# Two layers of a graph network: the orders of ScalarE and VectorE within a step, and a pair's radial features on 128 rows

## What was changed

In layer one:

- ScalarE does the gates of a pair behind `scale_pre` (`ev`), no longer ahead of `node_h`.
- VectorE's order is changed: `messages` is split into `products` and `messages`, `residual` and `scales` come earlier, and the edge shift (now `edge_h`) comes last.
- The edge shift is one subtraction over both tiles; its maximum with zero is done by ScalarE in the copy `hT`.
- The radial features of a pair stand on 128 rows (tile 0 on rows 0 to 63, tile 1 on 64 to 127), so that the second product has 64 rows for each tile. Their sums lie in bank 0 of `out_ps`, beside the rows. The second bias is added by a product of its own, in bf16 parts.

In layer two the two loads of a pair's base go to the two halves of `ev`, and their sum is written to `xo`. Setup makes the bias parts with six more small transfers.

```diff
+BESIDE = 4
 # setup
+                for j in range(PAIR):
+                    sp.dma_start(b2_parts[j * HALF + g:j * HALF + g + 1, :], b_parts[:, g, :]).then_inc(s_stack, 16)
-        hid_ps = xw_ps[:, :, xw:xw + P]
+        hid_ps = out_ps[:, 0, 2 * SW:2 * SW + P]
 # layer two's loads (SP)
-                    hold(sp, stored[t.slot], t.uses * per_store)
-                    sp.dma_start(xo[0:NT, t.slot, :, 0:D], rows_of(node_rows, t)).then_inc(xn_in[t.slot], 16)
-                    sp.dma_start(xn[0:NT, t.slot, :, 0:D], rows_of(sources[:, D:2 * D], t)).then_inc(xn_in[t.slot], 16)
+                    hold(sp, base_added, t.freed_m(RING))
+                    sp.dma_start(ev[0:NT, t.slot, :, 0, :], rows_of(node_rows, t)).then_inc(xn_in[t.slot], 16)
+                    sp.dma_start(ev[0:NT, t.slot, :, 1, :], rows_of(sources[:, D:2 * D], t)).then_inc(xn_in[t.slot], 16)
 # VectorE
+            def edge_h(t):
                 dve.wait_ge(mv_ready, t.n + 1)
                 hold(dve, hT_done, t.freed(2))
-                for j in range(b):
-                    ins = dve.tensor_scalar(he[:, t.half, :, j, :], in_parts(xg[:, t.slot, j, :]), mv[:, t.half, 0, j, 0:1], 0.0,
-                                            ALU.subtract, ALU.max)
-                ins.then_inc(he_ready, 1)
+                parts = "p j (c m) -> p c j m"
+                mean = mv[:, t.half, 0, 0:b, 0:1].unsqueeze(1).to_broadcast([P, PARTS_X, b, HALF])
+                dve.tensor_tensor(he[:, t.half, :, 0:b, :], xg[:, t.slot, 0:b, :].rearrange(parts, c=PARTS_X), mean,
+                                  ALU.subtract).then_inc(he_ready, 1)
...
                     gated_vectors(t)
                 if (t := T(7)) and first:
                     scales2(t)
+                if (t := T(2)) and first:
+                    residual(t)
                 if t := T(6):
                     new_rows(t)
-                    if first:
-                        stats2(t)
+                if t := T(3):
+                    products(t)
+                if (t := T(1)) and first:
+                    scales(t)
+                if (t := T(6)) and first:
+                    stats2(t)
+                if (t := T(0)) and first:
+                    stats(t)
+                if (t := T(6)) and first:
+                    means2(t)
+                if (t := T(0)) and first:
+                    means(t)
                 if t := T(3):
                     messages(t)
-                if (t := T(6)) and first:
-                    means2(t)
-                if (t := T(1)) and first:
-                    scales(t)
-                if (t := T(0)) and first:
-                    stats(t)
-                if t := T(3):
                     one_hot(t)
                 if (t := T(0)) and first:
-                    means(t)
-                if (t := T(2)) and first:
-                    residual(t)
+                    edge_h(t)
 # ScalarE
+                if first:
+                    act.activation(hid[:, t.half, 0, :], hid_ps, ACT.Silu).then_inc(hid_ready, 1)
...
-                act.copy(hT[:, t.slot, 0:HE + NT], near_ps)
+                act.activation(hT[:, t.slot, 0:HE + NT], near_ps, ACT.Relu)
...
-                if t := T(5):
-                    gates(t)
                 if (t := T(1)) and first:
                     node_h(t)
                 if (t := T(PRE)) and first:
                     scale_pre(t)
+                if t := T(5):
+                    gates(t)
 # TensorE, radial
-                if first:
-                    hold(pe, scaled_ready, t.freed(1))
                 hold(pe, hid_ready, t.freed(1))
+                if first:
+                    hold(pe, gated_ready, t.m if t.serial else t.n - BESIDE + 1)
                 for j in range(t.tiles):
+                    if first:
+                        ins = pe.matmul(hid_ps, fc1[:, j * HALF:j * HALF + P], ee_all[0:krad, t.slot, j, :], start=j == 0, stop=j == t.tiles - 1)
 # TensorE, edges
+                    for j in range(t.tiles):
+                        r = tile_rows(j)
+                        pe.matmul(w_ps[:, j, D:D + WN], one_rows[r, :], b2_parts[r, :], start=True, stop=False)
                 for j in range(t.tiles):
-                    ins = pe.matmul(w_ps[:, j, D:D + WN] if first else w_ps[:, j, :], hid[0:khid, t.half, j, :], w["fc2_"][:, :], start=True, stop=True)
+                    if first:
+                        r = tile_rows(j)
+                        ins = pe.matmul(w_ps[:, j, D:D + WN], hid[r, t.half, 0, :], w["fc2_"][r, :], start=False, stop=True)
 # TensorE, outputs
+                if first:
+                    pe.wait_ge(hid_ready, t.n + 1 if t.serial else min(t.n + BESIDE, NB))
```

More of the change, by code:

```diff
@@ L147, in build @@
         fc1_parts = sb("fc1_parts", [PARTS * PARTS * nf + PARTS, wts["fc1_0"].shape[1]], BF16)
+        one_rows = sb("one_rows", [P, P], BF16)
+        b2_parts = sb("b2_parts", [P, WN], BF16)
         S1 = RING + 1
@@ L207, in setup @@
     ident, iota_n, neghalf, zeros = v["ident"], v["iota_n"], v["neghalf"], v["zeros"]
-    xn, ee_sb, hid = v["xn"], v["ee_sb"], v["hid"]
+    xn, ee_sb, b2_parts = v["xn"], v["ee_sb"], v["b2_parts"]
     dst_rows, dst_next, row_last, sd = v["dst_rows"], v["dst_next"], v["row_last"], v["sd"]
@@ L255, in setup @@
     w_parts = sb("w_parts", [nf + 1, PARTS, wts["fc1_0"].shape[1]], BF16)
+    b_parts = sb("b_parts", [1, PARTS, WN], BF16)
     s_raw = sem("s_raw")
@@ L315, in _ @@
             sp.wait_ge(s_parts, 16)
-            sp.wait_ge(s_stack, 16 * (PARTS * PARTS + PARTS))
+            sp.wait_ge(s_stack, 16 * (PARTS * PARTS + PARTS + PARTS * PAIR))
         @block.scalar
@@ L336, in _ @@
             pool.memset(ee_sb[:, :, :, :], 1.0)
-            pool.memset(hid[:, :, :, :], 1.0)
+            pool.memset(v["one_rows"][:, :], 1.0)
             pool.memset(dflt[:, 0:2], 0)
@@ L399, in _ @@
             link(ins)
-            w1 = w["fc1_0"]
+            dve.memset(b2_parts[:, :], 0.0)
+            w1, w2 = w["fc1_0"], w["b2_0"]
+            link(dve.tensor_scalar(w2[:, W_VV:W_SS], w2[:, W_VV:W_SS], float(r3), None, ALU.mult))
             for g in range(PARTS):
-                ins = dve.tensor_copy(w_parts[:, g, :], w1[:, :])
+                dve.tensor_copy(w_parts[:, g, :], w1[:, :])
+                ins = dve.tensor_copy(b_parts[:, g, :], w2[:, :])
                 if g < PARTS - 1:
                     link(ins)
-                    link(dve.tensor_tensor(w1[:, :], w1[:, :], w_parts[:, g, :], ALU.subtract))
+                    dve.tensor_tensor(w1[:, :], w1[:, :], w_parts[:, g, :], ALU.subtract)
+                    link(dve.tensor_tensor(w2[:, :], w2[:, :], b_parts[:, g, :], ALU.subtract))
             ins.then_inc(s_wparts, 1)
@@ L494, in one_layer @@
     hidden = 64 if first else 100
-    khid = hidden + (1 if first else 0)
+    one_rows, b2_parts = v["one_rows"], v["b2_parts"]
     S1 = RING + 1
@@ L656, in chunk @@
                 sp.reg_add(edge, edge, P)
-                dst = xn if first else xo
-                sp.dma_start(dst[0:NT, t.slot, 0, 0:D], node_rows[bass.ds(tile * NT, NT), :]).then_inc(xn_in[t.slot], 16)
+                dst = xn[0:NT, t.slot, 0, 0:D] if first else ev[0:NT, t.slot, 0, 0, :]
+                sp.dma_start(dst, node_rows[bass.ds(tile * NT, NT), :]).then_inc(xn_in[t.slot], 16)
                 if not first:
-                    sp.dma_start(xn[0:NT, t.slot, 0, 0:D], sources[bass.ds(tile * NT, NT), D:2 * D]).then_inc(xn_in[t.slot], 16)
+                    sp.dma_start(ev[0:NT, t.slot, 0, 1, :], sources[bass.ds(tile * NT, NT), D:2 * D]).then_inc(xn_in[t.slot], 16)
             def finish(t, record, f):
@@ L744, in means @@
                 ins.then_inc(mv_ready, 1)
+            def edge_h(t):
+                b = t.tiles
                 dve.wait_ge(mv_ready, t.n + 1)
                 hold(dve, hT_done, t.freed(2))
-                for j in range(b):
-                    ins = dve.tensor_scalar(he[:, t.half, :, j, :], in_parts(xg[:, t.slot, j, :]), mv[:, t.half, 0, j, 0:1], 0.0,
-                                            ALU.subtract, ALU.max)
-                ins.then_inc(he_ready, 1)
+                parts = "p j (c m) -> p c j m"
+                mean = mv[:, t.half, 0, 0:b, 0:1].unsqueeze(1).to_broadcast([P, PARTS_X, b, HALF])
+                dve.tensor_tensor(he[:, t.half, :, 0:b, :], xg[:, t.slot, 0:b, :].rearrange(parts, c=PARTS_X), mean,
+                                  ALU.subtract).then_inc(he_ready, 1)
             def residual(t):
@@ L765, in add_base @@
                 dve.wait_ge(xn_in[t.slot], (t.uses + 1) * 32)
-                o = xo[0:NT, t.slot, 0:b, 0:D]
-                dve.tensor_tensor(o, o, xn[0:NT, t.slot, 0:b, 0:D], ALU.add).then_inc(base_added, 1)
+                if not t.serial:
+                    hold(dve, stored[t.slot], t.uses * per_store)
+                dve.tensor_tensor(xo[0:NT, t.slot, 0:b, 0:D], ev[0:NT, t.slot, 0:b, 0, :], ev[0:NT, t.slot, 0:b, 1, :],
```

(43 more changed lines are left out.)

## The computation

```python
h = jnp.maximum(_layernorm(x), 0.0)
# layer one, on h
xs, xv = s @ W1_s / 8, einsum(v, W1_v) / sqrt(32)
w = silu(edge_embed @ fc_w1 + fc_b1) @ fc_w2 + fc_b2      # 8 -> 64 -> 192 per edge
msg = concat(w_ss*xs[src]*sh0, w_vv*(xv[src].sh1)/sqrt(3), w_sv*xs[src]*sh1, w_vs*xv[src]*sh0)
agg = segment_sum(msg, dst, N) / sqrt(AVG_DEG)
out = agg @ W2 / sqrt(96) + h @ Wsc
feats = concat(silu(out_s[:, :64]), out_v * silu(out_s[:, 64:96]))
x = x + h + feats
# layer two, on layernorm and relu of the new x: the same shape of work with relu in the
# radial network (10 -> 100 -> 192), no gates; its result is x_out
```

## The kernel as it stood

| | value |
|---|---|
| time before | 2771.37 us |
| the profiled execution, its span | 2767.18 us, 2765.4 us |
| busy: PE, DVE, ACT, POOL | 2554.5 (92%), 2435.7 (88%), 1947.9 (70%), 1677.2 (61%) us |
| layer one, one pair (start of the gates L988 at 1001.73 and 1008.50) | 6.77 us |
| layer two, one pair (start of L1109 at 2204.17 and 2207.66) | 3.49 us |
| edge shift L748, DVE, 128x192, two a pair | 408 ns each |
| residual L759, DVE tensor_tensor, 128x384, one a pair | 549 ns |
| radial activation L937, ACT, 64x256 in layer one | 377 ns |

### Its profile

How to read it: one execution, slowest core, us unless ns; L and a number is a source line. 1 busy time by engine, 2 the same in 40 slices (tenths; PEclk the granted TensorE clock), 3 DMA queues, 4 the chain that set the end, 5 groups by cost and what they waited for, 6 DMA issues and landing times. The chain is left out here.

```text
span 2765.4 us, 92004 instructions
## 1 busy us (share of the span) xinstructions
PE 2554.5 (92%) x26822; PEld 2422.1 (88%) x26822; DVE 2435.7 (88%) x10400; ACT 1947.9 (70%) x5020; POOL 1677.2 (61%) x2035
## 2 busy tenths in 40 slices
PE   0699999999999999999999999939999999999997
PEld 0588888888888888888888888829999999999996
DVE  6599999999999999999999999719999999999996
ACT  1488888888888888888888888814444444444442
POOL 3566666666666666666666666416666666666662
PEclk9999999999999999999999999959999999999998
DMA  5244444444444444444444444216666666666663
GB/s 140 58 110 109 109 108 107 110 111 107 106 111 110 109 107 109 110 110 108 108 107 108 113 107 108 80 38 163 164 169 169 167 162 166 164 163 167 162 164 85
DMA packets 563858, 337.70 MB, mean 122 GB/s; under 512 B 220621, under 2 KB 545776, under 8 KB 563233
## 3 DMA queue, kind: packets, MB, share of 16 engines
q1 hardware_dynamic: 462125, 216.05, 30.9%
q0 software_dynamic: 48736, 83.76, 12.1%
q10 hardware_dynamic: 52500, 32.01, 4.1%
HBM read 199.51 MB, written 132.08 MB: 120 GB/s over the span
## 5 line engine op out<-in xcount | busy, mean ns | idle before, releaser
L679 POOL DMA_INDIRECT xg<-sources,win x501 | 539.6, 1077 | 370.2 <-DMA ee_sb<-in_ee 164.4
L679 POOL DMA_INDIRECT xg<-in_x,win x501 | 552.0, 1102 | 165.1 <-issue 153.6
L1133 PE MATMUL out_ps<-w_out,aggT 128*100 128x64 f32 (+2 forms) x6012 | 620.5, 253 | 1.1 <-ACT aggT L979 1.1
L1133 PEld LDWEIGHTS out_ps<-w_out,aggT 128*100 128x100 f32 x6012 | 593.3, 168 | 2.9 <-ACT aggT L979 2.9
L1121 PE MATMUL agg_ps<-sel,msg 128*128 128x100 f32 x4512 | 580.1, 279 | 4.6 <-DVE msg L824 4.4
L1121 PEld LDWEIGHTS agg_ps<-sel,msg 128*128 128x128 f32 x4512 | 537.4, 193 | 6.1 <-DVE msg L824 5.9
L1109 PE MATMUL xw_ps<-w_fc,hid 65*128 65x192 f32 (+1 forms) x2004 | 453.2, 349 | 1.4 <-ACT hid L937 1.4
L1109 PEld LDWEIGHTS xw_ps<-w_fc,hid 65*128 65x128 f32 (+1 forms) x2004 | 316.8, 191 | 12.8 <-ACT hid L937 2.4
L979 ACT COPY aggT<-agg_ps 128x600 f32<-128x600 f32 x377 | 247.7, 657 | 112.2 <-PE agg_ps L1121 92.4
L937 ACT ACTIVATE hid<-xw_ps 64x256 f32<-64x256 f32 (+1 forms) x502 | 193.1, 385 | 148.9 <-PE xw_ps L1092 148.8
L945 ACT ACTIVATE hn<-xn,nmr,rs 128x192 f32<-128x192 f32 x501 | 243.9, 536 | 57.3 <-DVE nmr L774 57.2
(11 more groups left out here) (148 smaller groups left out, 5587.9 us busy)
## 6 DMA issues: line engine op xcount, KB each, us to landing
sources<-ev SPq DMA_DIRECT2D x250, 250.0 KB
xn<-in_x SPq DMA_DIRECT2D x250, 125.0 KB
xmid<-xo SPq DMA_DIRECT2D x250, 125.0 KB
xo<-xmid SPq DMA_DIRECT2D x250, 125.0 KB
xn<-sources SPq DMA_DIRECT2D x250, 125.0 KB
out<-xo ACTq DMA_DIRECT2D x250, 125.0 KB
win<-edge_rec SPq DMA_DIRECT2D x1002, 3.5 KB
ee_sb<-ee_parts SPq DMA_DIRECT2D x501, 18.0 KB
```

The costliest lines, as they stand in the source:

```text
L679: pool.indirect_dma_start(out=xg[:, t.slot, j, 0:D], out_offset=None, in_=edge_rows, in_offset=bass.IndirectOffsetOnAxis(ap=win[:, t.slot, ...
L1133: ins = pe.matmul(rows[0:NT, j, c0:c1], aggT[:, t.half, j, k, :], w[f"out{k}_"][:, :], start=fresh, stop=True, skip_group_check=not fresh)
```

## On the chip

Run time went down by 5.4%.

The changed kernel takes 2620.62 us (median of 8 runs, 2617.80 to 2626.05) against 2769.88 us: 0.9461 of the time, interval 0.9451 to 0.9472, 149.3 us less.

What follows compares the result with a forecast made beforehand. The prediction took a loop between TensorE and ScalarE to set layer one's step. 250 pairs times 0.36 us is 90 us, less 2 us of setup, from 2771.4: 2683 us, with 2650 to 2730.

Steps and rivals of the forecast that it cites:

- the loop that the forecast named: Layer one: a loop between TensorE and ScalarE sets the step, 6.77 us for a pair of tiles.
- the transposition starts 0.36 us earlier: Layer one, TensorE's second transposition: with the gates behind `ev` it starts at 1010.45 against 1010.81.
- `ev` itself: Layer one, ScalarE: `hn` ends near 1009.15, `ev` follows near 1009.24, right behind its sums, and ends near 1010.17.
- TensorE's second radial product: Layer one: 0.92 us becomes 0.5 over two halves of the rows, plus 0.1 for bias; TensorE free near 1010.3.
- The other side: Layer one: VectorE's gating another microsecond late makes the step 7.0 us, the time about 2825 us; slower given 0.08.
- Layer two and setup: Layer two unchanged, TensorE being busy 500 of 500 us; setup's added small transfers cost some 2 us.

## Afterwards

### Why the prediction was wrong

The forecast was 2683 us with 2650 to 2730; measured were 2620.6. The direction and the loop that the forecast named were right; the size was not, and a second loop was left out.

**Main cause.** Two edits together make nearly all of the gain: ScalarE does the gates behind its scaling `ev` of the prepared node products, and the sums of the radial product leave the accumulator bank of the edge products. The kernel before with these two alone took 2638.4 us against 2773.9 beside it, 135 of the 149 us; with the rest of the change added, but the radial features still on 64 partitions, it was about the same (2636.5 us), and the features on 128 rows brought the last 16 us. The gates moved alone gave 2772.7 us, nothing; the changed kernel with the gates put back took 2728.5 us, with the radial sums put back 2686.4 us. The move of the sums alone, in the kernel before, was not tried. Each opens one of two loops through ScalarE and TensorE that were equally long, 6.77 us in the kernel before and with the gates moved alone: sums, rows, gates, the node scaling `hn`, `ev`, transposition; and sums, edge products, ScalarE's scaled copies of them, radial product. In the kernel before both stand closed in one pair: the transposition starts 0.28 us after `ev` ends, and the radial product 0.10 us after the scaled copies end. The 6.77 us were left as they were when only the first loop was opened.

**Step that failed: "the transposition starts 0.36 us earlier", taken as all that a pair gains.** The forecast let ScalarE's `ev` come earlier, with it TensorE's second transposition, which waits for `ev`, and held everything behind at its old length. Two terms of that sum were wrong. From the start of the products for `ev` to the transposition the kernel before took 2.53 us, forecast were 2.17, measured 2.05: 0.48 us gained, not 0.36. And the stretch from the transposition to the next sums was held at its old 1.09 us; it measured 0.99. With 0.02 us in the rest of the pair this is 0.60 us instead of 0.36, or 60 us of the miss of 62.

The second term was put at nothing without a reason. That stretch held a wait, for the radial product started 0.10 us after ScalarE's scaled copies, whose bank it shared. The diff named the move to another bank, and the forecast priced it only as a risk (a wait for VectorE's gating). Without that move the wait only passes on to the radial product, as the gates moved alone show: its weight load then waits 0.51 us a pair, where it waited 0.11. With the radial sums kept in the old bank the rest of the change took 2686.4 us: near the forecast, though not by the same terms, so that nearness is luck.

**`ev` itself.** Forecast to follow its products by 0.15 us and then last 0.93 us; it started 0.04 us after their end (1007.82 after 1007.78) and the transposition 0.26 us after its end. That is right in kind and 0.12 us too dear. Nearly all of the 0.12 lies in one reading: the forecast let `hn` start where the record of ScalarE's operation before it, `h`, ends, and in the changed kernel it starts 0.10 us ahead of that end (1006.85 against 1006.95). The records of ScalarE's consecutive operations overlap by so much.

**TensorE's second radial product.** Estimated at 0.5 us plus 0.1 for the bias, measured 0.52 us, with 0.09 us from the bias's start to its own. Right, and worth little: with the features back on 64 partitions the kernel took 2636.5 us, 16 us more, with TensorE full. What the Trainium skill states in "TensorEngine Tiling (Array Packing)", under Key Properties, that different tiles of the array can load weights and multiply in parallel, agrees with it: four records of 64 rows take 0.52 us, four of 65 rows 0.92 us. No run put both tiles on the same 64 rows, which would take the two halves apart from the one row less.

**The other side: VectorE's gating late.** The forecast feared that the radial product would wait for it, with a step of 7.0 us (which gives 2829 us, not its 2825). It did not happen. VectorE waits 0.27 us a pair for the gates (21.9 us in 81 pairs), gating ends near 1009.38, and the radial product that waits for it starts at 1009.90. But VectorE was tight in another place: with its old order in the changed kernel the time was 2738.5 us, as VectorE waited 0.61 us a pair for GpSimd's norm of the new rows (46.0 us in 75 pairs). The new order is no cause of the gain by itself, since with the two edits alone the old order did as well; with the other edits in place the kernel loses most of the gain without it, and why the two differ is open. The forecast gave the order no price.

**Layer two and setup.** No change was forecast for layer two, and its pair takes 3.49 us before and after, with TensorE full. Setup was put at 2 us; TensorE starts 0.9 us later.

### What to carry to other kernels

A wait that the profile names is only the loop that closes last; before pricing its removal, follow every start behind it to what releases it, and ask which of these come later by the same edit. A buffer shared by two stages (here a bank of accumulators) is such a hidden release: it showed as a start 0.10 us after another engine's end, with next to no idle time in the rows. An edit that yields nothing alone may be needed for most of the gain, so where two loops are nearly as long, an edit that opens one is judged only together with the edit that opens the other.

### What the runs showed of the hardware

GpSimd's recorded times are not fixed, and the long ones end a set time after VectorE's products. Between kernels with the same GpSimd instructions the mean of a gather was 1.10 us (before), 1.45 us (changed kernel) and 1.81 us (gates moved alone), and that of the 128x4 power 1.04 us (before), 1.08 us (changed kernel) and 2.11 us (VectorE's old order and GpSimd's order changed). From 1000 to 1300 us every gather of over 1.5 us that overlaps VectorE's products ended 1.00 us after their end (that of the messages where these follow at once) in the changed kernel, 0.82 us after it with the gates moved alone and with the two edits alone, and 0.98 us after it with VectorE's old order. The stretched power, 2.89 us, ended 0.91 us after a row of 1.9 us of VectorE operations, most of them with both inputs in SBUF. These are about the times that a gather (0.95 us) and a power (1.04 us) take undisturbed, as if both had hardly begun before VectorE was through.

The Trainium skill states, in "SBUF — State Buffer" under Who interferes with whom, that a VectorE instruction with two SBUF inputs contends with a GpSimd instruction that reads SBUF. The stretched power agrees with it; but in the kernel before a gather of 0.95 us stands in the middle of VectorE's products in nearly every pair, so the rows do not bear it out everywhere, and no run here took the second input away.

GpSimd records no waiting for another engine in the changed kernel. That does not make it the limit: with the features back on 64 partitions it records none either, while TensorE is full for 500 of 500 us. Whether it would be the next limit is open.
